# Six weight places, early weights for closely following runs, and divided scatters and combinations in a fused attention, expert and scan kernel

**Trace summary.** The page is one execution under the profiler, slowest core; times in us unless marked ns, Lnnn a source line. Parts: engine busy times, 40 slices in busy tenths (PEclk is TensorE's granted clock), DMA queues, the critical chain, the costliest instruction groups (busy, mean ns, idle before and its releaser), DMA issues.

```text
span 1286.8 us, 19304 instructions
## 1 busy us (share of the span) xinstructions
PE 1026.9 (80%) x5509; PEld 769.1 (60%) x5509; DVE 863.9 (67%) x2958; ACT 719.1 (56%) x2042; POOL 590.8 (46%) x660
## 2 busy tenths in 40 slices
PE   2677689768989878799897569788798898688883
PEld 1445478645666544376664247566677787477873
DVE  3666766676878887788868976576576677557331
ACT  3888677766877756577655335444355454332220
POOL 3200310135344446735437778644484566845142
PEclk9555579965999966699887579999899999789896
DMA  9400056303343100244320036436465474465783
GB/s 249 143 0 1 23 182 201 103 21 115 119 134 113 34 9 16 65 132 129 116 66 15 18 119 192 137 107 210 133 201 174 128 239 138 135 188 179 250 273 99
DMA packets 109721, 157.86 MB, mean 123 GB/s; under 512 B 10064, under 2 KB 79696, under 8 KB 109488
## 3 DMA queue, kind: packets, MB, share of 16 engines
q1 hardware_dynamic: 96736, 136.34, 34.0%
q0 software_dynamic: 8528, 18.19, 4.8%
q10 hardware_dynamic: 4352, 2.10, 0.6%
HBM read 129.52 MB, written 31.26 MB: 125 GB/s over the span
## 4 chain that ended last, share of the span: by engine, by line
PE 52%; DVE 22%; ACT 10%; issue 7%; POOL 5%; DMA 3%; SPq 0%; POOLq 0%; DVEq 0%; ACTq 0%
PE sc_bank L1417 12%; PE h_bank L1503 11%; PE h_bank L1512 11%; DVE Pw L1059 5%; ACT sc_bank L803 5%; PE mix_bank L1335 4%; PE sc_bank L1357 4%; ACT qk L794 3%; DVE nmx_b L1004 3%; DVE rings L1070 2%; DVE qk L991 2%; PE sc_bank L1434 2%; POOL gbuf L721 2%; POOL xg L708 1%; DMA wring<-wcat 1%
## 5 line engine op out<-in xcount | busy, mean ns | idle before, releaser
L651 POOL TENSOR_TENSOR rings<-Rs_b,Abc 128x512 f32<-128x512 f32 x128 | 162.9, 1273 | 275.9 <-DVE Pw L1059 275.1
L803 ACT ACTIVATE sc_bank<-sc_bank,nmx_b 128x256 f32<-128x256 f32 x512 | 228.4, 450 | 51.7 <-DVE nmx_b L1004 50.9
L875 ACT ACTIVATE hid<-h_bank 128x512 f32<-128x512 f32 x191 | 113.2, 597 | 239.8 <-PE h_bank L1503 239.8
L1417 PE MATMUL sc_bank<-Pw,upto 128*128 128x512 f32 x256 | 163.5, 725 | 87.0 <-DVE Pw L1059 86.7
L1503 PE MATMUL h_bank<-xT,wring 128*128 128x128 f32 x1528 | 214.4, 297 | 19.4 <-DVE xT L1187 11.5
L1503 PEld LDWEIGHTS h_bank<-xT,wring 128*128 128x128 f32 x1528 | 196.7, 207 | 35.0 <-DVE xT L1187 20.2
L1512 PE MATMUL h_bank<-wring,hid 128*128 128x128 f32 x1528 | 201.3, 287 | 12.6 <-ACT hid L875 12.6
L1512 PEld LDWEIGHTS h_bank<-wring,hid 128*128 128x128 f32 x1528 | 189.9, 201 | 15.1 <-ACT hid L875 13.8
L1004 DVE TENSOR_REDUCE nmx_b<-sc_bank 128x2 f32<-128x512 f32 x256 | 171.0, 683 | 41.1 <-PE sc_bank L1357 40.7
L1196 DVE COPY eos<-h_bank 128x128 f32<-128x128 f32 x191 | 53.6, 289 | 202.3 <-PE h_bank L1512 196.5
L721 POOL DMA_INDIRECT gbuf<-yg,pos x128 | 124.0, 968 | 97.3 <-DMA yg<-eos 34.0
(11 more groups left out here) (174 smaller groups left out, 1514.4 us busy)
## 6 DMA issues: line engine op xcount, KB each, us to landing
wring<-wcat SPq DMA_DIRECT2D x191, 512.0 KB, 4.3
stage<-xg SPq DMA_DIRECT2D x41, 256.0 KB, 5.9
yg<-eos SPq DMA_DIRECT2D x41, 256.0 KB
wcat<-in_w SPq DMA_DIRECT2D x16, 256.0 KB, 5.6
xg<-stage SPq DMA_DIRECT2D x2, 1536.0 KB, 11.6
X<-in_x SPq DMA_DIRECT2D x16, 128.0 KB, 4.5
xg<-xnb,pos POOLq DMA_INDIRECT x128
gbuf<-yg,pos POOLq DMA_INDIRECT x128, 2.6
```

The source lines that it names most:

```text
L651: pool.tensor_tensor(exp_slot(k).rearrange("p (n d) -> p n d", d=D), Rs[:, c].unsqueeze(1).broadcast_to([P, 4, D]), Abc[:, s].rearrange("p ...
L803: last = act.activation(s[:, c * L:(c + 1) * L], s[:, c * L:(c + 1) * L], ACT.Exp, bias=nmx_b[:, b % 2, c, r:r + 1], accum_out=Z_b[:, b % ...
L1417: last = pe.matmul(sc[2 + k % 2][:], w[:], v, start=(m == 0), stop=(m == len(products) - 1))
```

**Old kernel.**

| what | value |
|---|---|
| median of 3 executions | 1293.53 us (1283.13 to 1295.07) |
| profiled execution | 1288.54 us, span 1286.8 us |
| PE busy | 1026.9 us, 80% |
| PE weight loads busy | 769.1 us, 60% |
| DVE busy | 863.9 us, 67% |
| ACT busy | 719.1 us, 56% |
| POOL busy | 590.8 us, 46% |
| weights of a block, issue to landing | 4.3 us, 191 times |
| moved by DMA | 157.86 MB, mean 123 GB/s |

**Reference program.**

```python
x = x + attn_a(layernorm(x), ...)     # 16 heads; att = softmax(q k^T) summed over keys, times v
x = x + ffn(layernorm(x), ...)        # layer 1 of experts
x = x + attn_b(layernorm(x), ...)     # selective scan, 16 states
x = x + ffn(layernorm(x), ...)        # layer 2 of experts

def ffn(x, gate_w, w1, w2):           # 8 experts, top 2, d = 128, ff = 512
    top_vals, top_idx = top_k(x @ gate_w, 2)
    combine = einsum('tke,tk->te', one_hot(top_idx, 8), softmax(top_vals))
    h = relu(einsum('td,edf->etf', x, w1))
    out = einsum('etf,efd->etd', h, w2)
    return einsum('etd,te->td', out, combine)
```

**Modification.** The weights have six places in place of four. For a run in `EARLY`, the weights of blocks 0 and 1 are loaded ahead of its first two stages of rows, and the rest of the first six behind them. Later stages are issued two blocks after multiples of four. The scatters of a phase that has the last part of a scan and no middle part are spread over six halves, not put into the first. The second of two combinations that are placed together lies one half later; gathers and output stores stay in their halves.

```diff
-    WR = 4
+    WR = 6
...
-        def final_at(n, half, later=0):
-
-            return [b for p, h, bs in FINAL for b in bs if (n - p) * HALVES + half - h == later]
+        def final_at(n, half, later=0, apart=0):
+
+            return [b for p, h, bs in FINAL for i, b in enumerate(bs) if (n - p) * HALVES + half - h == later + apart * i]
...
                 sp.wait_ge(*route_dve[ly].at("eb", g))
+                if r in EARLY:
+                    for b in range(2):
+                        load_block_weights(r, b)
                 load_stage(r, 0)
                 load_stage(r, 1)
-                for b in range(2):
+                for b in range(2 if r in EARLY else 0, WR):
                     load_block_weights(r, b)
 
             for r in range(len(RUNS)):
                 if r not in EARLY:
                     begin(r)
-                    for b in range(2, WR):
-                        load_block_weights(r, b)
                 load_stage(r, 2)
                 for b in range(WR, NBS[r]):
-                    if b % 4 == 0 and 3 <= b // 4 + 1 < STORES[r]:
-                        load_stage(r, b // 4 + 1)
+                    if b % 4 == WR % 4 and 3 <= (b - WR) // 4 + 3 < STORES[r]:
+                        load_stage(r, (b - WR) // 4 + 3)
                     load_block_weights(r, b)
...
                 if r + 1 in EARLY:
                     begin(r + 1)
-                    for b in range(2, WR):
-                        load_block_weights(r + 1, b)
                 store_rows(r, last)
...
-                        spread = HALVES if cm is not None else 1
+                        spread = HALVES if cm is not None else 6 if ct is not None else 1
...
-                    for b in final_at(n, half, 6):
+                    for b in final_at(n, half, 6, apart=1):
                         combine(2, b)
```

**Forecast.** Expert-block matmuls were taken to bound the stages from the second layer's runs on, with small waits. Gains of 5 and 1 us less 2.5 us given back made near 3.5 us of 1290: 1288 us, range 1277 to 1297.

**Effect.** Change in run time: +0.56%.

The changed kernel is slower: 1295.64 us median of 37 executions (1289.45 to 1304.95) against 1288.11 us of the kernel before (1279.59 to 1295.07, also 37). The ratio is 1.0056, 95% interval 1.0041 to 1.0071. The time lies inside the range that was given, but the forecast was a small gain and the change costs 7.5 us.

What follows compares the result with a forecast made beforehand.

Steps and rivals of the forecast that it cites:

- 2.5 us given back through gathers and scatters: Forecast loss set against gains of 5 and 1 us; the stall terms counted, the scatter effects taken as cancelling.
- The stall behind the combination: Tensor engine's 5.32 us wait for ScalarE's activation, behind late gathers: about 1 us longer, 1 to 2 us at next pair.
- I take these two as cancelling: Scatters: freed folds (1.1 us of waiting) against last scatter issued about 3 us later, delaying rows and previous run's last store.
- The weights, 5 of 6.8 us gained: From 1104 us on, six places and earlier loads remove 5 of 6.8 us the tensor engine waits for expert weights.
- The divided pair's gain of 1 us: Pair holds VectorE 2.43 us, following copy 2.05 us late on tensor engine; half moves away, about 1 us saved.
- The centre of 1288 us: Predicted time, near 3.5 us (0.3%) gained; within 1% given 0.82, faster by over 1% 0.12.
- The way forecast as the strongest to slower: Late gathers and scatters stall in-order queues, some 3 us at three places, no weight gain: about 1302 us.

**Why the prediction was wrong.**

Main cause: of two combinations that VectorE did together, the second, moved one half later (a half is the program's slot of order, sixteen to a phase), frees a gather buffer later, and GpSimd stands at the gather with a scan product behind it. With only the combination of sequence 7 moved by one half, the kernel before took 1292.13 us, 0.49% more (0.29 to 0.69), and got a wait of 5.61 us of the tensor engine before one down projection (the second matmuls of an expert block), which then took 3.78 us in place of 2.05; the changed kernel has the same 5.61 and 3.78 us. With the combinations put together again and all else as changed it took 1288.18 us, 0.42% less than the changed kernel (0.15 to 0.69). The whole change costs 0.56% (0.41 to 0.71): 1295.64 us against 1288.11. The forecast was 5 us gained from weights, 1 us from divided combinations and 2.5 us given back through gathers and scatters.

**The stall behind the combination, given as 1 us at the first place and 1 to 2 us at the next: the mechanism was right, the second size was off, and this is the term that failed most.** The first grew by 0.89 us (5.32 to 6.21), as said. At the second the wait was new and 5.61 us long. The 1 to 2 us are about the length of one combination (1.26 us). But the half into which it moved begins with the copies of two expert blocks' results, which wait for the tensor engine's down projections: the first combination began at 1168.05 us and the second at 1173.94, 5.9 us apart. The product on GpSimd followed at 1179.46, and ScalarE, which needs it before it can do the next hidden activation, had waited 10.52 us. Against the kernel before 4.6 us were lost up to the product. After the stall the granted clock of the tensor engine was 0.50 (1.2 GHz) for the next sixteen matmuls, against 1.00 (2.4 GHz) before, and that took another 1.7 us; the forecast had no term for it. With the combinations together these matmuls wait 0.23 us and take 2.05 us again. At the first place the clock was low behind the stall in both kernels, so only the 0.89 us were added there. That it is the queue order and not the work of the combination was shown by gathering two of the sequences two halves later, behind the product: with the combinations still apart the kernel took 1286.40 us, 0.64% less than the changed kernel (0.34 to 0.94), and the stall was gone.

The Trainium skill says in "PSUM — Partial Sum Buffer", section "Engine vs sequencer instructions", that the queues of ScalarE, VectorE and GpSimd are strictly first in, first out. The traces agree: the product begins only when the gathers ahead of it are issued, and the activation only after the exponential ahead of it.

**The scatters over six halves, "I take these two as cancelling": wrong.** Spread alone in the kernel before they cost 0.33% (0.09 to 0.56), 1291.44 us. That the last scatter is issued about 3 us later was right (2.8 us, counted from the first). But the fold that they free, a sum of the scan on GpSimd, was worth a wait of 1.07 us; the rows that come late cost 3.83 us of waiting at the start of the run of two sequences, and 2.38 us (1.53 before) for weights behind them. The last three scatters now stand behind the last fold, which waits for a result of VectorE. Put back inside the whole change they gave nothing that was measured (1294.21 against 1295.64 us as medians; by the ratios, 1.0002 plus or minus 0.0026), and in the trace the start of that run then waits 4.18 us for the previous run's last store. The two do not add up with the order of the loads.

**The weights, 5 of 6.8 us gained: too much by the rows, and wrong in what it brings.** Of the 6.8 us, 3.08 lay at the start of the run of three sequences, whose loads the change does not bring forward: its first weights still stand behind its rows, and that wait stayed (3.66 us). The other five waits, 3.7 us together, went. With only the six places and the new order of the loads the kernel took 1286.11 us, 0.10% less than before (0.35% less to 0.15% more). In all the wait for weights fell by 3.1 us, but the tensor engine then ran into the next two waits, for rows (2.8 to 5.2 us, with a new one at the last run, whose weights now stand ahead of its rows) and for block results that wait for the last store of the run before (5.8 to 9.2 us). A wait was counted as gained without asking what ends last once it is gone.

**The divided pair's gain of 1 us, read at the combination of sequences 10 and 11: not there, but at another.** There the two still ran as one block of 2.61 us on VectorE, and the tensor engine waits 1.78 us for rows and 0.89 us for the copy in place of 2.05 us for the copy. Near the end, where no scan is left on GpSimd, dividing the combinations of sequences 13 and 14 cut a wait of the tensor engine from 2.53 to 1.11 us, and the last sixteen matmuls ran at the higher clock (2.32 against 4.15 us). With the combinations divided and two sequences gathered later that wait was 1.95 us and the last eight matmuls were slow again (2.07 us), so this gain is not a steady one.

**Added up from single runs:** 0.49 for the combination, 0.33 for the scatters, less 0.10 for the loads is 0.72% (0.32 to 1.12), and 0.56 was measured; the intervals meet, and the scatters share a wait with the store.

**The centre of 1288 us** came out of 1293.53 us, the median of three executions, and a profile of 1288.54. The median of 37 is 1288.11: what was meant as 3.5 us less than 1291 or so was no change against the true base. That 1295.64 us lies within 1277 to 1297 us is owed to the width of the range and not to the sum. The way forecast as the strongest to slower, late gathers and scatters stalling the queues with nothing gained from weights, is close to what happened, though as one loss of 6.3 us and smaller ones and not as three of some 3 us; 1302 us was too much for it.

**What to carry to other kernels.**

Before moving an operation by one slot of a static schedule, look which buffer it frees, who waits for that buffer, and what stands behind the waiter in its queue; a slot later can mean a whole block of another engine's work later, not the length of the operation. A stall of the tensor engine can cost more than its length: here the matmuls behind the new one took 3.78 us in place of 2.05. A wait that is removed is gained only down to the next wait that ends just before it. If something must move later, move the one that needs its buffer behind the work that doesn't.

**What the runs showed of the hardware.**

Executions of the same kernel differ by more than the effects studied here (1279.59 to 1295.07 us before), and traces drift apart where the kernels are the same: matched one by one, VectorE's instructions were 4.65 us earlier at 1080 us in the kernel with only the combination of sequence 7 moved than in the kernel before, though its edit acts some 80 us later. The jump at one spot was the steadier measure: the stall of 5.61 us came out the same to 0.01 us in three kernels: the changed one, the same with its scatters put back, and the kernel before with only the combination of sequence 7 moved.

Behind this stall the granted clock was 0.50 to 0.51 (1.2 GHz) and the sixteen matmuls took 3.78 us in all three of these kernels; in the kernel with the combinations together, where they waited 0.23 us, it was 1.00 (2.4 GHz) and they took 2.05 us.

A gather by indirect DMA held GpSimd for 0.95 us in the median (0.94 to 1.14 in the changed kernel), with 0.30 us between most of them, so the three gathers in front of a product cost it 3.5 us (1175.97 to 1179.46). The Trainium skill gives, in "DMA: Bandwidth & Descriptors", section "Specifications", a first-byte latency of about 1 us for DMAs issued by GpSimd; the time that these hold the engine, which is another quantity, is of that size. From issue to landing a gather took 2.6 us in the median, and no run here shows when its first byte moved.
